# A two-layer graph attention kernel on eight cores: the residual premade with the offset, GpSimd adds and outputs, a head by chunks

## Chip, cores and metric

The kernel runs on the eight cores of one Trainium2 chip, each with 8 of the 64 graphs. The metric is the device time of the slowest core in microseconds. The median of three runs is 124.61 us (124.57 to 125.61).

## What is computed

For each graph x has 128 tokens of 384 features, adj is a 0/1 matrix of 128 x 128. Two layers follow each other, then a residual and a last normalisation, all in float32:

```
for l in 0, 1:
    m_left, m_right = h @ W_left[l].T, h @ W_right[l].T
    u_left, u_right = h @ m_left.T / sqrt(384), h @ m_right.T / sqrt(384)
    u = u_left * (upper triangle and diagonal of adj) + u_right * (upper triangle of adj).T
    e = exp(u) * adj;  attention = e / (row sum of e + 1e-10)
    ctx = attention @ (h @ W_lin[l] + b_lin[l])
    h = relu((ctx - mean) / (std + 1e-3) * ln_a[l] + ln_b[l])        # std with 383
out = layernorm(x + h)                                               # eps 1e-5
```

## The kernel before

The eight graphs of a core form two groups of four; a group's tokens (512) are the columns of a product. A batch k is one graph in one layer: k 0 to 7 are layer 0, 8 to 15 layer 1. Every float32 product is split in a high and a low half (`hi` rounded, `lo` the rest) and done as three matmuls: hi*hi, hi*lo, lo*hi (`passes`, L341). So each tensor that goes into a product costs a high half, made by ScalarE, and a low half, made by VectorE.

TensorE's order is written out by hand in its block (from L480): 17 warm-up products (L483), `project_first` (the six m tiles of group 0 in layer 0, left and right side, three output chunks each), then `linear`, `scores`, `context`, `project` and `transpose` calls. A tile of m (128 x 512) goes to a ring of three PSUM banks (the last three of `project_first` go to the context banks); ScalarE makes its high half (`m_high`, L593), VectorE its low half (`m_low`, L877), and that frees the bank. `scores(k)` needs all six m tiles of its group cleared. VectorE merges the two sides (L912), gates the scores (L920), multiplies exp by adj (L926) and makes the low half of the attention (L932). `gates(g)` (L870) prepares adj once per group; it needs adj landed.

The head is in `project_first`: chunk 0 of the input features for both sides first (x in two halves for the left side), then for each tile chunks 1 and 2 together. The weights arrive in four transfers, x of group 0 in two, and FIRST_WEIGHTS gives the order in which ScalarE (L564) and VectorE (L810) split the six chunks. The second group's x is cast by ScalarE (`second_x_high`, L574); the first of these casts stands ahead of `m_high(0, 2)`.

Layer 1 ends on VectorE: `gained` (context times ln_a, L977), `ln_scales`, `scale_offset` (times the row's scale plus ln_b, L984), `relu_residual` (max with 0 plus the residual, with the row sum, L992), `out_mean`. ScalarE squares around the mean (`out_squares`, L654), GpSimd makes variance, root and shift for pairs of batches (L1238, L1244, L1250), ScalarE writes the output (`output`, L674). Batches 12 and 13 are the last pair; 14 and 15 go one by one, their roots are ScalarE's, and the statistics of 15 are made by VectorE (`out_statistics`, L1006), as is its output (`late_output`, L1026). GpSimd otherwise only makes the roots of the layer norms (L1232). All transfers are issued by the SP queue in the written order: inputs at the start, the residual's x (`x_tok`) when the layer 1 weights have been split, outputs last (L332 to L336).

## Time and profile before

| | |
|---|---|
| median of the timed runs | 124.61 us |
| profiled execution, slowest core (core 3, die 0, clock 0.814) | span 133.6 us |
| the same execution, die 1, cores 4 to 7 | spans 120.9, 122.2, 123.0, 120.3 us |
| core 6: TensorE matmuls busy | 110.0 us (89%), 598 instructions |
| core 6: VectorE | 86.6 us (70%) |
| core 6: ScalarE | 66.3 us (54%) |
| core 6: GpSimd | 9.9 us (8%) |

The page gives the profiled execution's time as its spans; it has no other. The time of a run also holds what lies around the span of its slowest core. In this execution die 0 had a lower granted TensorE clock than die 1, so the rows below are of cores of die 1, except three groups of GpSimd's small instructions. Busy shares are averages over the span: what is to be read is where an engine stands idle and for whom.

### The profile page before, as it was taken

How to read it: one execution, taken by the hardware profiler on the slowest of the kernel's cores; microseconds unless marked ns; L12 is line 12 of the kernel's file. 1: busy time of each engine (PE TensorE's matmuls, PEld its weight loads, DVE VectorE, ACT ScalarE, POOL GpSimd, SP SyncE). 2: the span in 40 equal slices, each digit the busy share in tenths (PEclk: the TensorE clock that was granted, in tenths of full speed). 3: DMA queues.
4: the chain of work that ended last, by engine and by line, in shares of the span. 5: the costliest groups of instructions: out<-in, count | busy, mean ns of one | idle time of the engine just before them, and what ended most of it. 6: DMA issues, size and time to landing. Idle time of an engine off the chain costs nothing.

```text
span 133.6 us, 1701 instructions; the slowest of 8 cores (120.3 to 133.6 us)
## 1 busy us (share of the span) xinstructions
PE 121.9 (91%) x598; PEld 111.2 (83%) x598; DVE 87.8 (66%) x223; ACT 66.8 (50%) x138; POOL 9.8 (7%) x28
## 2 busy tenths in 40 slices
PE   6996999999999999999999999999999999999200
PEld 6965889999898889999888899999888889998100
DVE  0546646966967858195997533286697763888981
ACT  3113814544556243981155135861835355678971
POOL 2000000000020300000020200000201030060020
PEclk9998888888888888888888888888888888888865
DMA  3899999700000000700060000000000000200206
GB/s 97 198 278 334 396 332 301 181 27 0 0 2 0 5 0 2 234 2 0 0 235 5 0 0 0 0 0 0 5 0 0 2 0 0 118 0 0 118 0 236
DMA packets 3751, 10.38 MB, mean 78 GB/s; under 512 B 544, under 2 KB 1568, under 8 KB 3744
## 3 DMA queue, kind: packets, MB, share of 16 engines
q1 hardware_dynamic: 3744, 10.29, 24.4%
q8 instruction: 4, 0.07, 0.2%
q14 instruction: 3, 0.02, 0.1%
HBM read 8.72 MB, written 1.57 MB: 77 GB/s over the span
## 4 chain that ended last, share of the span: by engine, by line
PE 82%; DMA 6%; DVE 4%; ACT 3%; SPq 1%; issue 1%; DVEq 0%
PE tile L343 17%; PE tile L344 17%; PE tile L342 17%; DMA z<-w_feat_dram 6%; PE u_bank L344 5%; PE u_bank L343 5%; PE u_bank L342 5%; PE tile L355 4%; PE c_bank L355 4%; PE tile L478 2%; PE c_bank L460 2%; PE c_bank L467 2%; PE c_bank L462 2%; DVE residual L992 1%; ACT L644 1%
## 5 line engine op out<-in xcount | busy, mean ns | idle before, releaser
L593 ACT ACTIVATE m_hi<-tile 128x512 fp32r<-128x512 f32 x21 | 12.5, 596 | 27.4 <-PE tile L344 25.3
L343 PE MATMUL tile<-ht_lo,w_hi 128*128 128x512 f32 x54 | 23.4, 433 | 0.0
L344 PE MATMUL tile<-ht_hi,w_lo 128*128 128x512 f32 x54 | 23.4, 433 | 0.0
L342 PE MATMUL tile<-ht_hi,w_hi 128*128 128x512 f32 x54 | 23.4, 433 | 0.0
L877 DVE TENSOR_TENSOR m_lo<-tile,m_hi 128x512 fp32r<-128x512 f32 x21 | 14.4, 686 | 12.2 <-ACT m_hi L593 12.1
L342 PE MATMUL tile<-w_hi,ht_hi 128*128 128x384 f32 x48 | 17.7, 368 | 0.0
L344 PE MATMUL tile<-w_hi,ht_lo 128*128 128x384 f32 x48 | 17.6, 368 | 0.0
L343 PE MATMUL tile<-w_lo,ht_hi 128*128 128x384 f32 x48 | 17.6, 367 | 0.0
L342 PE MATMUL u_bank<-m_hi,ht_hi 128*128 128x256 f32 x48 | 15.0, 312 | 0.0
L343 PE MATMUL u_bank<-m_lo,ht_hi 128*128 128x256 f32 x48 | 14.6, 304 | 0.0
L344 PE MATMUL u_bank<-m_hi,ht_lo 128*128 128x256 f32 x48 | 14.6, 304 | 0.0
L344 PEld LDWEIGHTS tile<-ht_hi,w_lo 128*128 128x128 f32 x54 | 11.8, 218 | 2.4
L342 PEld LDWEIGHTS tile<-ht_hi,w_hi 128*128 128x128 f32 x54 | 11.8, 219 | 2.0
L343 PEld LDWEIGHTS tile<-ht_lo,w_hi 128*128 128x128 f32 x54 | 11.8, 218 | 2.0
L604 ACT ACTIVATE hlin_hi<-hlin 128x384 fp32r<-128x384 f32 x14 | 7.3, 523 | 11.3 <-DVE hlin L888 11.2
L888 DVE TENSOR_TENSOR hlin<-tile,bias 128x384 f32<-128x384 f32 x14 | 7.8, 554 | 4.7 <-PE tile L344 4.7
L343 PEld LDWEIGHTS tile<-w_lo,ht_hi 128*128 128x128 f32 x48 | 10.5, 219 | 0.3
L342 PEld LDWEIGHTS tile<-w_hi,ht_hi 128*128 128x128 f32 x48 | 10.5, 218 | 0.3
L344 PEld LDWEIGHTS u_bank<-m_hi,ht_lo 128*128 128x128 f32 x48 | 10.6, 221 | 0.0
L343 PEld LDWEIGHTS u_bank<-m_lo,ht_hi 128*128 128x128 f32 x48 | 10.6, 221 | 0.0
L342 PEld LDWEIGHTS u_bank<-m_hi,ht_hi 128*128 128x128 f32 x48 | 10.6, 221 | 0.0
L344 PEld LDWEIGHTS tile<-w_hi,ht_lo 128*128 128x128 f32 x48 | 10.5, 218 | 0.0
(105 smaller groups left out, 217.6 us busy)
## 6 DMA issues: line engine op xcount, KB each, us to landing
residual<-x_tok_dram SPq DMA_DIRECT2D x2, 768.0 KB, 5.0
residual<-w_feat_dram SPq DMA_DIRECT2D x2, 576.0 KB, 15.5
out_dram<-residual SPq DMA_DIRECT2D x3, 384.0 KB, 2.4
adj<-adj_pair_dram SPq DMA_DIRECT2D x2, 512.0 KB, 12.5
z<-w_feat_dram SPq DMA_DIRECT2D x2, 384.0 KB, 8.4
x_in<-x_feat_dram SPq DMA_DIRECT2D x1, 768.0 KB, 12.6
hlin<-w_feat_dram SPq DMA_DIRECT2D x1, 576.0 KB, 11.5
x_in<-w_feat_dram SPq DMA_DIRECT2D x1, 576.0 KB, 15.2
```

The source lines that it names most:

```text
L342: nc.tensor.matmul(dst, lhs_hi, rhs_hi, start=first, stop=False)
L343: nc.tensor.matmul(dst, lhs_hi, rhs_lo, start=False, stop=False)
L344: return nc.tensor.matmul(dst, lhs_lo, rhs_hi, start=False, stop=last)
L355: return nc.tensor.matmul(place(("m", 0, side * HC + oc))[:, columns], w[:, 0, side, hc, chunk(oc)], x[:, hc, columns], start=hc == 0 and ...
L460: nc.tensor.matmul(dst, att_hi[:, b], hlin_hi[:, b, :], start=True, stop=False)
L462: nc.tensor.matmul(dst, att_lo[:, b], hlin_hi[:, b, :], start=False, stop=False)
L467: nc.tensor.matmul(dst, att_hi[:, b], hlin_lo[:, b, :], start=False, stop=True)\
L478: last = nc.tensor.transpose(place(key)[:, chunk(b)], z[g][:, b, chunk(hc)], identity[:])
L593: nc.scalar.activation(m_hi[:, t % HC, t // HC, :], place(key)[:], ACT.Copy)\
L604: nc.scalar.activation(hlin_hi[:, b, 0:H], source, ACT.Copy).then_inc(hlin_hi_done, 1)
L877: nc.vector.tensor_tensor(m_lo[:, t % HC, t // HC, :], place(key)[:], m_hi[:, t % HC, t // HC, :].bitcast(F32), ALU.subtract)\
L888: nc.vector.tensor_tensor(hlin[:, place_in_group(k), :], place(key)[:, 0:H], bias[:, k // LAYER1, :], ALU.add).then_inc(tile_drained[TILE_ ...
```

## The change

With c for context times ln_a times the row's scale, and o for ln_b, relu(c + o) equals max(c, -o) + o. GpSimd makes minus o once (`negate_offset`) and adds o to the residual of each group (`raise_residual`, 128 x 1536). VectorE sums the raised residual by rows (`raised_sums`, `raised_means`); in place of `scale_offset` and `relu_residual` it has `clamp` (one instruction with its row sum); GpSimd adds the residual for batches 8 to 14 (`pool_sum`), VectorE for 15 (`add_residual`). `out_mean` joins two sums. The statistics of 15 are now a square on ScalarE. GpSimd writes outputs 12 and 13 (`pool_output`); the store of 14 is issued by ScalarE's queue. Batches 12 and 13 are no pair any more.

In the head the weights of layer 0 come in seven pieces and x of group 0 in three, in the order of use, and `project_first` finishes chunk 0 of both sides, then 1, then 2. There are 15 warm-up products. The orders of all engines are new; the diff shows their start and end.

```diff
-WARM_UP = 17
+WARM_UP = 15
...
-ACT_ROOTS = 7
+ACT_ROOTS = 8
+
+POOL_SUMS = 15
...
-FIRST_WEIGHTS = [(0, LEFT), (0, RIGHT), (1, LEFT), (2, LEFT), (1, RIGHT), (2, RIGHT)]
+FIRST_WEIGHTS = [(0, LEFT, 0, P), (0, LEFT, P, H), (0, RIGHT, 0, H), (1, LEFT, 0, H), (1, RIGHT, 0, H),
+                 (2, LEFT, 0, H), (2, RIGHT, 0, H)]
+
+
+def weights_ready(chunk, side, oc=HC - 1):
+
+    return max(i for i, (c, k, first, _) in enumerate(FIRST_WEIGHTS)
+               if c == chunk and k == side and first <= oc * P) + 1
...
+PAIRED = 12
+SPANS = [(k, k + 2) for k in range(0, PAIRED, 2)] + [(k, k + 1) for k in range(PAIRED, BATCHES)]
 FIRST_OUT_SPAN = LAYER1 // 2
...
+            def first_weights(i):
+                c, k, first, last = FIRST_WEIGHTS[i]
+                sp.dma_start(raw_w[0][k][:, c, first:last], w_feat[0, k, :, c, first:last])\
+                  .then_inc(w0_landed[i], DMA)
+
+            def first_x(c):
+                sp.dma_start(x_in[0][:, c], x_feat[0, :, c]).then_inc(x0_landed[c], DMA)
+
+            first_weights(0)
+            first_x(0)
+            first_weights(1)
+            first_weights(2)
+            first_x(1)
+            first_weights(3)
+            first_weights(4)
+            first_x(2)
+            first_weights(5)
+            first_weights(6)
...
-            for g, b in ((0, 0), (0, 2), (1, 0)):
-                sp.wait_ge(result_done, g * G + b + 2)
-                sp.dma_start(out[g, :, b:b + 2], residual[g][:, b:b + 2]).then_inc(stored, DMA)
-            sp.wait_ge(result_done, LAYER1 - 1)
-            sp.dma_start(out[1, :, 2], residual[1][:, 2]).then_inc(stored, DMA)
+            for b in (0, 2):
+                sp.wait_ge(result_done, b + 2)
+                sp.dma_start(out[0, :, b:b + 2], residual[0][:, b:b + 2]).then_inc(stored, DMA)
+            sp.wait_ge(pool_result_done, 2)
...
                 for side in (LEFT, RIGHT):
                     for oc in range(HC):
+                        pe.wait_ge(w0_hi_done, weights_ready(0, side, oc))
+                        if side == LEFT and oc == 0:
+                            for half in range(2):
+                                pe.wait_ge(x0_hi_done, half + 1)
+                                first_part(LEFT, 0, 0, 0, half)
+                        else:
+                            first_part(side, oc, 0, 0)
+                        pe.wait_ge(w0_lo_done, weights_ready(0, side, oc))
+                        first_part(side, oc, 0, 2)
+                        if oc == 0:
+                            pe.wait_ge(x0_lo_done, 1)
+                        first_part(side, oc, 0, 1)
+                for side in (LEFT, RIGHT):
+                    pe.wait_ge(w0_hi_done, weights_ready(1, side))
+                    pe.wait_ge(x0_hi_done, 3)
+                    for oc in range(HC):
+                        first_part(side, oc, 1, 0)
+                    pe.wait_ge(x0_lo_done, 2)
+                    for oc in range(HC):
+                        first_part(side, oc, 1, 1)
+                    pe.wait_ge(w0_lo_done, weights_ready(1, side))
+                    for oc in range(HC):
+                        first_part(side, oc, 1, 2)
...
             linear(0)
+            linear(2)
             linear(1)
-            linear(2)
             scores(0)
             scores(1)
+            linear(3)
             scores(2)
             scores(3)
-            linear(3)
-            context(0)
-            context(1)
             project(1, 0)
             project(1, 1)
+            context(0)
+            project(1, 2)
+            context(1)
             linear(4)
...
             linear(6)
+            project(2, 0)
             linear(7)
             context(4)
             context(5)
-            project(2, 0)
...
             def out_squares(k):
                 g, b = group(k), place_in_group(k)
                 act.wait_ge(mean_done, span_of(k) - FIRST_OUT_SPAN + 1)
+                if k < POOL_SUMS:
+                    act.wait_ge(pool_summed_done, k - LAYER1 + 1)
+                else:
+                    act.wait_ge(summed_done, k - POOL_SUMS + 1)
...
+            def store(k):
+                g, b = group(k), place_in_group(k)
+                act.wait_ge(result_done, G + 1)
+                nc.scalar.dma_start(out[g, :, b], residual[g][:, b]).then_inc(stored, DMA)
...
             first_weights_high(3)
+            first_weights_high(4)
+            first_weights_high(5)
+            first_weights_high(6)
             m_high(0, 0)
-            first_weights_high(4)
+            first_linear_high()
             m_high(0, 1)
-            first_weights_high(5)
-            first_linear_high()
-            second_x_high(0)
             m_high(0, 2)
             m_high(0, 3)
             m_high(0, 4)
+            m_high(0, 5)
             hlin_high(0)
-            m_high(0, 5)
+            second_x_high(0)
+            second_x_high(1)
             hlin_high(1)
...
             squares(14)
+            ln_root(8)
+            out_squares(12)
+            squares(15)
+            ln_root(9)
+            out_squares(13)
             output(11)
-            ln_root(7)
-            squares(15)
-            out_squares(12)
-            out_squares(13)
-            ln_root(8)
             out_squares(14)
-            output(12)
-            out_root(7)
-            output(13)
             out_root(8)
+            out_squares(15)
+            out_root(9)
             output(14)
+            store(14)
...
-            def scale_offset(k):
+            def raised_sums(g):
+                dve.wait_ge(raised_done, g + 1)
+                nc.vector.reduce_sum(raised_sum[:, g * G:(g + 1) * G], residual[g][:], axis=AXIS.X)\
+                  .then_inc(raised_sum_done, 1)
+
+            def raised_means(g):
+                dve.wait_ge(raised_sum_done, g + 1)
+                nc.vector.tensor_scalar(raised_mean[:, g * G:(g + 1) * G], raised_sum[:, g * G:(g + 1) * G],
+                                        -1.0 / H, None, ALU.mult).then_inc(raised_mean_done, 1)
+
+            def clamp(k):
+
                 zk = z[group(k)][:, place_in_group(k)]
                 dve.wait_ge(gained_done, k - LAYER1 + 1)
                 dve.wait_ge(ln_scale_done, span_of(k) + 1)
-                nc.vector.scalar_tensor_tensor(out=zk, in0=zk, scalar=ln_scale[:, k:k + 1], in1=offset[:],
-                                               op0=ALU.mult, op1=ALU.add).then_inc(offset_done, 1)
-
-            def relu_residual(k):
+                if k == LAYER1:
+                    dve.wait_ge(minus_offset_done, 1)
+                nc.vector.scalar_tensor_tensor(out=zk, in0=zk, scalar=ln_scale[:, k:k + 1], in1=minus_offset[:],
+                                               op0=ALU.mult, op1=ALU.max, accum_out=clamped_sum[:, k:k + 1])\
+                  .then_inc(clamped_done, 1)
+
+            def add_residual(k):
                 g, b = group(k), place_in_group(k)
-                dve.wait_ge(offset_done, k - LAYER1 + 1)
-                if b == 0:
-                    dve.wait_ge(residual_landed[g], DMA)
-                nc.vector.scalar_tensor_tensor(out=residual[g][:, b], in0=z[g][:, b], scalar=0.0,
-                                               in1=residual[g][:, b], op0=ALU.max, op1=ALU.add,
-                                               accum_out=out_sum[:, k:k + 1] if k < BATCHES - 1 else None)\
+                dve.wait_ge(clamped_done, k - LAYER1 + 1)
+                nc.vector.tensor_tensor(residual[g][:, b], z[g][:, b], residual[g][:, b], ALU.add)\
                   .then_inc(summed_done, 1)
 
             def out_mean(s):
                 k0, k1 = SPANS[s]
-                dve.wait_ge(summed_done, k1 - LAYER1)
-                nc.vector.tensor_scalar(minus_mean[:, k0:k1], out_sum[:, k0:k1], -1.0 / H, None, ALU.mult)\
-                  .then_inc(mean_done, 1)
-
-            def out_statistics(k):
-
-                dve.wait_ge(summed_done, k - LAYER1 + 1)
-                nc.vector.bn_stats(out_stats[:], residual[group(k)][:, place_in_group(k), :])\
-                  .then_inc(out_stats_done, 1)
-                dve.wait_ge(out_stats_done, 1)
-                nc.vector.bn_aggr(out_moments[:], out_stats[:]).then_inc(out_moments_done, 1)
+                dve.wait_ge(clamped_done, k1 - LAYER1)
+                dve.wait_ge(raised_mean_done, group(k0) + 1)
+                nc.vector.scalar_tensor_tensor(out=minus_mean[:, k0:k1], in0=clamped_sum[:, k0:k1],
+                                               scalar=-1.0 / H, in1=raised_mean[:, k0 - LAYER1:k1 - LAYER1],
+                                               op0=ALU.mult, op1=ALU.add).then_inc(mean_done, 1)
...
             first_x_high(1)
             first_x_low(0)
             first_weights_low(1)
+            first_weights_low(2)
             first_x_high(2)
+            first_x_low(1)
+            first_weights_low(3)
+            first_weights_low(4)
             first_x_high(3)
-            first_x_low(1)
+            first_weights_low(5)
+            first_weights_low(6)
             first_x_low(2)
-            first_weights_low(2)
-            first_weights_low(3)
             m_low(0, 0)
-            first_weights_low(4)
-            first_weights_low(5)
+            first_linear_low()
             m_low(0, 1)
-            first_linear_low()
+            gates(0)
+            bias_sum()
+            m_low(0, 3)
             m_low(0, 2)
-            m_low(0, 3)
             hlin_bias(0)
+            m_low(0, 5)
+            m_low(0, 4)
             second_x_low(0)
-            m_low(0, 4)
-            m_low(0, 5)
+            bias_mean()
+            second_x_low(1)
...
+            attend(9)
+            gained(12)
+            attention_low(8)
             row_eps(12)
-            gained(12)
             row_eps(13)
+            attention_low(9)
             gained(13)
-            attend(8)
             ln_scales(6)
-            attention_low(7)
-            scale_offset(12)
             hlin_low(14)
-            scale_offset(13)
-            attention_low(8)
-            relu_residual(12)
+            clamp(12)
+            ln_scales(7)
+            out_mean(6)
+            clamp(13)
             hlin_low(15)
             row_eps(14)
-            relu_residual(13)
             gained(14)
-            out_mean(6)
-            ln_scales(7)
-            scale_offset(14)
+            ln_scales(8)
+            out_mean(7)
+            clamp(14)
+            gained(15)
             row_eps(15)
-            relu_residual(14)
-            gained(15)
-            out_mean(7)
-            ln_scales(8)
-            scale_offset(15)
-            relu_residual(15)
-            out_statistics(15)
-            out_scales(7)
-            out_shifts(7)
+            ln_scales(9)
+            out_mean(8)
+            clamp(15)
+            out_mean(9)
+            add_residual(15)
             out_scales(8)
+            out_shifts(8)
+            out_scales(9)
             late_output(15)
...
+            def negate_offset():
+                pool.wait_ge(constants_set, 7)
+                pool.wait_ge(norm_consts_landed, 4 * DMA)
+                nc.gpsimd.tensor_scalar(minus_offset[:], offset[:], -1.0, None, ALU.mult)\
+                  .then_inc(minus_offset_done, 1)
+
+            def raise_residual(g):
+
+                pool.wait_ge(residual_landed[g], DMA)
+                nc.gpsimd.tensor_tensor(residual[g][:], residual[g][:],
+                                        offset[:].unsqueeze(1).to_broadcast([P, G, H]), ALU.add)\
+                  .then_inc(raised_done, 1)
+
+            def pool_sum(k):
+                g, b = group(k), place_in_group(k)
+                pool.wait_ge(clamped_done, k - LAYER1 + 1)
+                if b == 0:
+                    pool.wait_ge(raised_done, g + 1)
+                nc.gpsimd.tensor_tensor(residual[g][:, b], z[g][:, b], residual[g][:, b], ALU.add)\
+                  .then_inc(pool_summed_done, 1)
...
+            def pool_output(k):
+                g, b = group(k), place_in_group(k)
+                pool.wait_ge(out_shift_done, span_of(k) - FIRST_OUT_SPAN + 1)
+                nc.gpsimd.tensor_scalar(residual[g][:, b], residual[g][:, b], out_scale[:, k:k + 1],
+                                        out_shift[:, k:k + 1], ALU.mult, ALU.add).then_inc(pool_result_done, 1)
...
+            negate_offset()
             ln_root(0)
             ln_root(1)
+            raise_residual(0)
             ln_root(2)
+            raise_residual(1)
             ln_root(3)
             ln_root(4)
+            pool_sum(8)
             ln_root(5)
+            pool_sum(9)
             out_variance(4)
+            pool_sum(10)
+            pool_sum(11)
             out_rstd(4)
+            out_variance(5)
             out_shifts(4)
-            out_variance(5)
             out_rstd(5)
             out_shifts(5)
             ln_root(6)
+            ln_root(7)
+            pool_sum(12)
+            pool_sum(13)
             out_variance(6)
+            pool_sum(14)
+            out_variance(7)
             out_rstd(6)
+            out_rstd(7)
             out_shifts(6)
+            out_shifts(7)
+            pool_output(12)
+            pool_output(13)
```

## Rows read from the trace of the kernel before

**Rows 1.** Span and mean granted clock of each core

```profile
core 6: 123.0 us, clock 0.969
core 7: 120.3 us, clock 0.969
```

**Rows 2.** Timeline of core 6: start, us, instruction, idle before and releaser

```profile
8.30 0.97 PE L355 MATMUL c_bank<-ht_hi,w_hi 128*128 128x512 f32 x3 [0.33 <-ACT w_hi L564]
...
11.41 0.50 PE L355 MATMUL tile<-ht_hi,w_hi 128*128 128x512 f32 x1 [0.76 <-ACT w_hi L564]
...
19.78 0.34 PE L342 MATMUL tile<-w_hi,ht_hi 128*128 128x384 f32 x1
...
22.12 0.63 ACT L574 ACTIVATE ht_hi<-x_in 128x512 fp32r<-128x512 f32 x1 [5.58 <-DMA x_in<-x_feat_dram]
...
23.27 0.69 DVE L877 TENSOR_TENSOR m_lo<-tile,m_hi 128x512 fp32r<-128x512 f32 x1 [5.33 <-ACT m_hi L593]
...
23.88 0.68 DVE L877 TENSOR_TENSOR m_lo<-c_bank,m_hi 128x512 fp32r<-128x512 f32 x1
...
24.02 0.45 PE L342 MATMUL tile<-w_hi,ht_hi 128*128 128x384 f32 x1 [0.93 <-DVE m_lo L877]
...
25.69 0.28 PE L342 MATMUL u_bank<-m_hi,ht_hi 128*128 128x256 f32 x1
...
26.28 0.39 PE L342 MATMUL u_bank<-m_hi,ht_hi 128*128 128x256 f32 x1
```

**Rows 3.** Timeline of core 7, first product of the scores

```profile
23.66 0.28 PE L342 MATMUL u_bank<-m_hi,ht_hi 128*128 128x256 f32 x1
```

**Rows 4.** Core 6, window: PE, PEld, DVE, ACT, POOL busy; PEclk, DMA share, GB/s

```profile
90.00:100.00 10.00, 10.00 (x47) 8.41 (x46) 9.49 (x27) 4.70 (x13) 1.52 (x3) 1.00 0.00 1
```

**Rows 5.** Timeline of core 6, its end

```profile
112.05 0.55 DVE L992 SCALAR_TENSOR_TENSOR residual<-z,residual 128x384 f32<-128x384 f32 x1
...
112.84 0.56 DVE L898 TENSOR_TENSOR hlin_lo<-tile,hlin_hi 128x384 fp32r<-128x384 f32 x1 [0.24 <-ACT hlin_hi L604]
...
119.58 0.48 DVE L1026 TENSOR_SCALAR residual<-residual,out_moments,out_scale 128x384 f32<-128x384 f32 x1
...
120.40 0.43 SPq L336 DMA_DIRECT2D out_dram<-residual  x1
```

**Rows 6.** DMA issues of core 6: start, duration; then KB and us to landing

```profile
1.64 0.42 SPq L308 DMA_DIRECT2D z<-w_feat_dram  x1
...
5.75 0.73 SPq L315 DMA_DIRECT2D adj<-adj_pair_dram  x1
...
z<-w_feat_dram SPq DMA_DIRECT2D x1, 192.0 KB, 6.1
...
adj<-adj_pair_dram SPq DMA_DIRECT2D x1, 512.0 KB, 14.2
```

**Rows 7.** Timeline of core 6, GpSimd (POOL) and what VectorE ran beside it

```profile
43.89 0.71 DVE L870 COPY_PREDICATED adj<-triangles,adj 128x512 f32<-128x512 uint32 x1
...
44.05 1.06 POOL L1232 TENSOR_TENSOR root<-moments,half 128x2 f32<-128x2 f32 x1 [6.20 <-DVE moments L950]
...
70.15 0.69 POOL L1232 TENSOR_TENSOR root<-moments,half 128x2 f32<-128x2 f32 x1 [6.09 <-DVE moments L950]
...
99.14 0.19 POOL L1238 TENSOR_SCALAR out_var<-out_square_sum 128x2 f32<-128x2 f32 x1 [4.02 <-ACT z L654]
...
107.16 0.61 POOL L1238 TENSOR_SCALAR out_var<-out_square_sum 128x2 f32<-128x2 f32 x1 [6.79 <-ACT z L654]
...
107.17 0.55 DVE L895 TENSOR_TENSOR hlin_lo<-hlin,hlin_hi 128x384 fp32r<-128x384 f32 x1
```

**Rows 8.** Groups of GpSimd instructions, core 3: count | busy us, mean ns | idle

```profile
L1250 POOL TENSOR_TENSOR out_shift<-minus_mean,out_scale 128x2 f32<-128x2 f32 x3 | 0.6, 196 | 0.2
L1258 POOL MEMSET pick_rows<- 128x128 f32 x1 | 0.2, 205 | 0.0
...
L1256 POOL MEMSET hlin_hi<- 128x8 f32 x1 | 0.1, 106 | 0.0
```

372 lines of the change are left out of this document (174 added, 198 removed), and 9 rows, old and new, of the table TILES.

## The prediction, made before the result was known

> **What bounds the kernel now.** I read the spans by core first. The median of the timed runs is 124.61 us (124.57 to 125.61). In the profiled execution the four cores of die 0 ran at a lower granted clock than die 1, so I argue from die 1: its slowest core, core 6, spans 123.0 us at clock 0.969, the fastest, core 7, 120.3 [rows 1]. I take core 6 as the core that sets the time, and 124.61 - 123.0 = 1.6 us as what lies around its span.
>
> Next the timeline of core 6. The reader is to see where TensorE stops. It waits 0.33 us at 8.30 for the high half of the second weight chunk, 0.76 us at 11.41 for the next, and starts lin 0 at 19.78. Then it waits 0.93 us at 24.02 for a low half of an m tile. Behind that stands a DMA: ScalarE sat idle 5.58 us until 22.12 for the second group's x, and four evictions of m tiles were queued behind that instruction. VectorE sat idle 5.33 us in its turn. The scores start at 25.69 and are held up twice more by about 0.24 each (the gap ahead of 26.28 is one), so they start in effect at 26.2 [rows 2]. On core 7, where that x came earlier, they start at 23.66 [rows 3]. Between the two cores the start differs by 2.5 us with its hold-ups, the span by 2.7 [rows 1]: from there on both run the same course, TensorE without a gap up to context 15.
>
> Last the end of core 6. VectorE is the bound there: it is at 9.49 of 10 us already in the stretch from 90 to 100 [rows 4], hands the last low half to TensorE from 112.84, and works in one row up to the last output at 119.58; the last store is issued at 120.40, 2.6 us before the end [rows 5].
>
> **The change, part by part.**
>
> Head. The seven weight pieces and three x pieces carry the bytes of the old six transfers in finer order, with four more issues on the SP queue (about 0.45 us each, so 1.8 us later for each later transfer). I cost that at nothing: transfers issued at 1.64 and 5.75 took 6.1 and 14.2 us to land [rows 6], so bytes, not issues, set the landing. If this cover is gone, adjacency and x come 1.8 us later. TensorE now has chunk 0 of both sides, then chunk 1, then 2. From 8.30 (the right side of chunk 0, whose bytes in front are the same 640 KB) 45 products of 0.233 us (36 of them ran from 11.41 to 19.78) follow without the wait of 0.76 for chunks 1 and 2 together: 8.30 + 10.5 = 18.8 for lin 0, against 19.78. Two warm-up products fewer cost nothing: TensorE waits for x in any case.
>
> Now all six m tiles complete within 3.4 us of each other, and VectorE must clear them. Its new order is low half 0, the linear weights, low half 1, the gates of group 0, the bias sum, low halves 3 and 2. The gates wait for adjacency, which landed at 5.75 + 14.2 = 19.95 [rows 6]. An operation of 512 columns takes 0.69 and the next starts after 0.61 [rows 2], so I take 0.08 off each duration: gates 0.63 [rows 7], bias sum 0.47 (0.55, as other 384-column operations [rows 5]), two low halves 1.2. Tile 2 is clear at 22.3. TensorE, through with lin 0 and lin 2 (1.57 each, as lin 1 from 24.02 to 25.69 less its slow restart) at 21.9, waits 0.4 us for it, runs lin 1 until 23.9, and finds tiles 5 and 4 cleared by 23.95. The scores start at 23.9: **2.3 us earlier** than 26.2. ScalarE's cast of the second x now stands behind all six evictions and lin 0's high half, after 22.12 in any case.
>
> Middle. The sums of the raised residual are two VectorE reductions of 1536 columns (about 1.7 us each, from 0.55 for 384) in a stretch where VectorE is ahead of TensorE; TensorE has projects 1,0 and 1,1 ahead of context 0 and project 2,0 ahead of lin 7, so more work covers each chain. I cost both at 0. If the cover goes, low halves of the m tiles are late next and TensorE's three-bank ring stops.
>
> GpSimd. Its adds are not in this trace. From the two memsets, 99 ns more for 120 columns, 0.82 ns a column [rows 8]: a lower end for 384 columns is 0.5 us (one pass), I take two passes for two inputs, 0.2 + 0.63 = 0.83, and the upper end is twice that, 1.7. For 1536 columns: 1.45, 2.7, 5.4. The output form (one input) I take at 0.55. Alone these lie beside other work, as GpSimd is idle nearly always.
>
> Do they hold up VectorE? The trace shows the opposite direction. GpSimd's small variance step takes 0.19 us at 99.14 but 0.61 at 107.16, beside a VectorE subtraction with both inputs in SBUF; its root takes 0.69 at 70.15 but 1.06 at 44.05, beside the gates, which also read two SBUF tensors and end at 44.60 [rows 7]. So one blocks the other. The Trainium skill states this as a rule ("SBUF — State Buffer", section "Who interferes with whom"): a VectorE instruction with two SBUF inputs and a GpSimd one that reads SBUF exclude each other for the whole instruction, whoever came first, and one whose other input is in PSUM does not take part. In the direction that the rows show, the trace agrees with it; for a long GpSimd instruction ahead of VectorE no row here shows it. By the rule in full the sum would be that of rival A, by the rows alone that of rival D.
>
> Tail. VectorE loses the adds of 12, 13 and 14 (0.55 each [rows 5]), but 12 and 13 are no pair any more (four operations twice, some +0.5 in all), each clamp reads its accumulator (0.08) and each batch has its own mean and ln scale (+0.5). The statistics of 15 become a square on ScalarE, about even. Net 0.35 less: last output at 119.2 instead of 119.58. But outputs 12 and 13 now end GpSimd's row: add 14 after its clamp (115.6) to 116.45, variance 0.2, two roots 1.5, two shifts 0.5, two outputs 1.1: 119.9; and the SP queue issues the store of 12 and 13 ahead of that of 15, 0.38 each: 120.4. So the last issue stays at 120.4. With blocking, the mean of 12 waits about 0.5 behind add 12 and the ln step of 15 about 0.3 behind add 14 (add 13 lies beside two operations that read PSUM): VectorE +0.8, the last issue 120.9, **+0.5**. I take this value, since the rows show that the port is exclusive.
>
> Sum: 123.0 - 2.3 + 0.5 = 121.2 on core 6, plus 1.6: **122.8**.
>
> **Rivals.**
> A, the port also stops the middle. The raising add of group 0 (2.7 us) falls beside the low half of the right weights, hlin and the last low halves of project 1; blocked until it ends, VectorE clears m tile 1,5 about 0.6 us after TensorE wants it, and in the stretch 90 to 100, full at 9.49 [rows 4], four adds cost up to 0.6 more. For it: both long rows [rows 7]. Against: roots of 0.69 beside VectorE work are not always stretched, and 2.1 us of adds leave that stretch. 122.8 + 1.2 = 124.0.
> B, slower: GpSimd's adds cost the upper end, 1.7. Place: the tail, add 12 to output 13. VectorE waits 3.1 more, GpSimd's row goes from 119.9 to 123.9, the last store to 124.3 (+3.9), and a raise of 5.4 us takes some 2 from TensorE: 124.6 - 2.3 + 3.9 + 2 = 128.2. It decides from about 1.2 us an add. For: a root of two columns takes 0.69, so GpSimd is slow by the instruction. Against: a shift, which is a plain two-input operation, takes 0.20 [rows 8].
> C, the head gives nothing: later issues do push adjacency back 1.8 us, and the gates, now ahead of four low halves, hold TensorE for it: 25.7 instead of 23.9, so 122.8 + 1.8 = 124.6. For: the wait is new and six evictions are queued behind it. Against: landing went by bytes.
> D, no blocking at all and a last store at 120.0: 121.9.
>
> **Numbers.** The forecast has 0.48, A 0.14, B 0.13, C 0.15, D 0.10. The range goes from 121.5 (D with a little more from core 6's waits) to 124.9 (A and C with their bounds) and leaves out B and a little more. A measurement of this kernel tells about 1% (1.25 us) from no change. Faster by more than that, under 123.36: D and most of the forecast, 0.55. Within: A, C and the rest, 0.31. Slower: B and a piece of A, 0.14.
>
> **What would show it.** Right: lin 0 at about 18.8 and scores at about 24 on the late cores, spans of die 1 closer together; an add on GpSimd of 0.8 to 1.0; VectorE's two-input operations longer beside it. Wrong: the gates waiting for adjacency after 21; TensorE gaps in project 1 or 2; GpSimd's output 13 ending after VectorE's last output by over 1 us.

## The result, and the profile after

The changed kernel takes 129.82 us (129.38 to 130.93), measured beside 124.63 for the kernel before: a ratio of 1.044 (95% interval 1.039 to 1.049). I had forecast 122.8 with a range up to 124.9, so it went the other way. All ratios compare only executions in which neither die ran at a lower clock than the other. In the profiled execution the cores span 125.8 to 127.8 us. That leaves about 2.0 us around the slowest core, where the prediction had 1.6.

Spans of the three slowest cores of the kernel after:

```profile
core 3: 127.8 us, clock 0.958
core 4: 127.7 us, clock 0.968
core 5: 127.7 us, clock 0.952
```

I compare core 4 of after with core 6 of before, the core that I argued from [rows 1]; core 4 is within 0.1 us of the slowest. All of core 4's waits of TensorE on other engines, as the profile groups them (total, times, longest), in the kernel after:

```profile
PE u_bank L370 <- DVE m_lo L913: 2.4, 1, 2.4
PE u_bank L512 <- DVE m_lo L1072: 1.2, 1, 1.2
PE tile L383 <- DVE ht_hi L836: 1.2, 1, 1.2
PE tile L370 <- DVE m_lo L913: 1.1, 2, 0.9
PE c_bank L496 <- DVE hlin_lo L934: 0.7, 1, 0.7
PE c_bank L489 <- ACT hlin_hi L633: 0.3, 1, 0.3
```

The same list for the kernel before, core 6:

```profile
PE u_bank L483 <- DVE m_lo L1032: 1.2, 1, 1.2
PE tile L342 <- DVE m_lo L877: 0.9, 1, 0.9
PE tile L355 <- ACT w_hi L564: 0.8, 1, 0.8
PE c_bank L460 <- ACT hlin_hi L604: 0.5, 1, 0.5
PE c_bank L355 <- ACT w_hi L564: 0.3, 1, 0.3
```

Its wait for an m tile's low half is the one of the head, at 24.02. The first and the fourth row of the kernel after are new and lie in the middle of the kernel, where TensorE waited for nothing before. The timeline of core 4 of the kernel after shows what makes them:

```profile
47.65 3.47 POOL L1288 TENSOR_TENSOR residual<-residual,offset 128x1536 f32<-128x1536 f32 x1
48.11 3.03 DVE L995 SCALAR_TENSOR_TENSOR ln_den<-root,row_eps_of 128x2 f32<-128x2 f32 x1
51.45 0.68 DVE L913 TENSOR_TENSOR m_lo<-tile,m_hi 128x512 fp32r<-128x512 f32 x1
...
52.18 0.39 PE L370 MATMUL u_bank<-m_hi,ht_hi 128*128 128x256 f32 x1 [2.40 <-DVE m_lo L913]
...
66.28 3.54 POOL L1288 TENSOR_TENSOR residual<-residual,offset 128x1536 f32<-128x1536 f32 x1
67.42 2.68 DVE L962 TENSOR_TENSOR delta<-expd,adj 128x256 f32<-128x256 f32 x1
70.03 0.68 DVE L913 TENSOR_TENSOR m_lo<-tile,m_hi 128x512 fp32r<-128x512 f32 x1
...
70.76 0.50 PE L370 MATMUL tile<-ht_hi,w_hi 128*128 128x512 f32 x1 [0.93 <-DVE m_lo L913]
...
123.69 0.33 SPq L362 DMA_DIRECT2D out_dram<-residual  x1
123.93 0.41 ACTq L709 DMA_DIRECT2D out_dram<-residual  x1
124.06 0.43 SPq L364 DMA_DIRECT2D out_dram<-residual  x1
```

A VectorE step on two columns is on record for 3.03 us and ends when GpSimd's raise of the residual ends, at 51.1. The low half of m tile 1,5 is queued behind it, and TensorE waits for that ahead of its next product of `scores(4)`. Nineteen microseconds later the second raise does the same to VectorE's product of 128x256 (exp times adj), 2.68 us; the reduction that ran on VectorE just before it, from 65.76, took 1.74 us beside the same raise. GpSimd's groups on core 4 (count, busy us, mean ns) give the prices that the trace of before did not have:

```profile
L1297 POOL TENSOR_TENSOR residual<-z,residual 128x384 f32<-128x384 f32 x7 | 7.1, 1019 | 11.2 <-DVE z L1033 11.2
L1288 POOL TENSOR_TENSOR residual<-residual,offset 128x1536 f32<-128x1536 f32 x2 | 7.0, 3506 | 0.0
...
L1321 POOL TENSOR_SCALAR residual<-residual,out_scale,out_shift 128x384 f32<-128x384 f32 x2 | 1.3, 662 | 0.0
```

The span's difference, 127.7 - 123.0 = +4.7, falls into four stretches:

| stretch | before, core 6 | after, core 4 | difference |
|---|---|---|---|
| start to first product of the scores | 25.69 | 25.22 | -0.5 |
| from there to the start of context 14 | 86.08 | 90.45 | +4.4 |
| context 14 to the last issue of a store | 8.63 | 8.39 | -0.2 |
| last issue to the end of the span | 2.6 | 3.6 | +1.0 |

Of the +4.4, 3.3 are the two waits above. The last +1.0 follows three stores issued within 0.4 us.

There is a second price of the long wait. The windows of core 3 of the kernel after, 1 us each (length; busy of PE, PEld, DVE, ACT, POOL with the number of instructions; granted clock; DMA share and GB/s):

```profile
52.00:53.00 1.00, 1.00 (x8) 1.00 (x8) 0.53 (x2) 0.20 (x1) 0.00 (x0) 0.65 0.00 0
53.00:54.00 1.00, 1.00 (x6) 1.00 (x5) 0.62 (x2) 0.38 (x1) 0.00 (x0) 0.50 0.00 0
54.00:55.00 1.00, 1.00 (x7) 1.00 (x6) 0.00 (x0) 1.00 (x3) 0.00 (x0) 0.50 0.00 0
55.00:56.00 1.00, 1.00 (x8) 1.00 (x7) 0.69 (x1) 1.00 (x4) 0.00 (x0) 0.64 0.00 0
```

Behind the wait (on core 3 it ends at 50.90) the clock falls to 0.50, the 1.2 GHz level, for some 3 us. In this execution it does so on cores 3 and 5 and on no other core. From the first product of the scores to context 14 these two take 92.0 us, the six others 90.4 to 90.5: the fall costs 1.5 to 1.6 us on a core that has it. That is how core 3, whose scores started at 23.94, became the slowest, 0.1 us longer than core 4, which had no fall.

### The profile page after: what moved, and what is told of

It reads as the page before. It is cut to its first block, busy times and chain, and to the rows that moved or that the text cites. A ratio compares the mean times of both kernels' runs of the same rounds, so it can differ in the third digit from the quotient of the medians.

```text
span 127.8 us, 1737 instructions; the slowest of 8 cores (125.8 to 127.8 us)
## 1 busy us (share of the span) xinstructions
PE 112.1 (88%) x594; PEld 99.0 (77%) x594; DVE 95.0 (74%) x228; ACT 65.8 (51%) x141; POOL 28.7 (22%) x44
## 3 DMA queue, kind: packets, MB, share of 16 engines
q1 hardware_dynamic: 4176, 10.10, 25.2%
## 4 chain that ended last, share of the span: by engine, by line
PE 51%; DVE 27%; ACT 8%; issue 5%; DMA 4%; SPq 1%; POOL 0%; DVEq 0%; ACTq 0%
PE tile L370 9%; PE tile L371 9%; PE tile L372 9%; PE c_bank L383 5%; DMA z<-w_feat_dram 4%; DVE z L1033 4%; DVE m_lo L913 4%; PE u_bank L370 4%; PE u_bank L372 3%; PE u_bank L371 3%; DVE ln_den L995 3%; PE tile L383 3%; PE tile L507 3%; DVE delta L962 2%; DVE stats L983 2%
## 5 line engine op out<-in xcount | busy, mean ns | idle before, releaser
L370 PE MATMUL tile<-ht_hi,w_hi 128*128 128x512 f32 x54 | 21.4, 397 | 0.9 <-DVE m_lo L913 0.9
L371 PE MATMUL tile<-ht_lo,w_hi 128*128 128x512 f32 x54 | 21.2, 392 | 0.0
L372 PE MATMUL tile<-ht_hi,w_lo 128*128 128x512 f32 x54 | 21.2, 392 | 0.0
L370 PEld LDWEIGHTS tile<-ht_hi,w_hi 128*128 128x128 f32 x54 | 10.2, 188 | 3.4 <-DVE m_lo L913 1.4
L1276 POOL TENSOR_TENSOR root<-moments,half 128x2 f32<-128x2 f32 x4 | 4.1, 1016 | 36.2 <-DVE moments L986 36.2
L372 PEld LDWEIGHTS tile<-ht_hi,w_lo 128*128 128x128 f32 x54 | 10.1, 188 | 2.3
L371 PEld LDWEIGHTS tile<-ht_lo,w_hi 128*128 128x128 f32 x54 | 10.1, 188 | 1.8
L660 ACT ACTIVATE z<-c_bank,ln_shift,ln_scale 128x384 f32<-128x384 f32 x8 | 5.1, 668 | 9.3 <-DVE ln_shift L1005 9.3
L370 PEld LDWEIGHTS tile<-w_hi,ht_hi 128*128 128x128 f32 x48 | 9.0, 188 | 0.9 <-DVE m_lo L913 0.6
L1297 POOL TENSOR_TENSOR residual<-z,residual 128x384 f32<-128x384 f32 x7 | 7.1, 1021 | 11.2 <-DVE z L1033 11.2
```

The source lines that it names most:

```text
L370: nc.tensor.matmul(dst, lhs_hi, rhs_hi, start=first, stop=False)
L371: nc.tensor.matmul(dst, lhs_hi, rhs_lo, start=False, stop=False)
L372: return nc.tensor.matmul(dst, lhs_lo, rhs_hi, start=False, stop=last)
L660: nc.scalar.activation(z[group(k)][:, place_in_group(k), :], c_bank[k % C_BANKS][:, 0:H], ACT.Identity, bias=ln_shift[:, k:k + 1], scale=l ...
L1276: nc.gpsimd.tensor_tensor(root[:, k0:k1], source, half[:, 0:k1 - k0], ALU.pow)\
L1297: nc.gpsimd.tensor_tensor(residual[g][:, b], z[g][:, b], residual[g][:, b], ALU.add)\
```

## The experiments

Ratios are to the kernel before, measured beside each run on the same chip. The runs of this section are spread over four chips: e1, e3, e4 and e6 share one, the control, e2, e5 and e8 another, e9 to e12 a third, e13 and e14 a fourth. A difference between two runs of different chips also holds what the chips differ by; where that matters, I go by the ratios or by stretches of the traces.

**e1, raises without their length.**

```
-  tensor_tensor(residual[g][:], residual[g][:], offset[:]...broadcast([P, G, H]), ALU.add)
+  tensor_tensor(residual[g][:, 0, 0:2], residual[g][:, 0, 0:2], offset[:, 0:2], ALU.add)
```

> The kernel after the change, but GpSimd's two raises of the residual take 2 of the 1536 columns, so the offset is missing from the other 1534; every wait, sum and order stays. In the trace of the changed kernel the two raises took 3.5 us each; beside the first a step of VectorE on 128x2 took 3.03 us (0.15 elsewhere), beside the second a product of 128x256 took 2.68 us (0.42 elsewhere), and TensorE then idled 2.4 us ahead of scores 4 and 0.9 us near 70.8. Theory (the raise holds VectorE off SBUF, the low half of an m tile comes late, the three-bank ring stops): both steps are back at 0.15 and 0.42 us, both idles of TensorE are gone, and so is the fall of the granted clock to 0.50 near 53 us on core 3; the time is 3.0 to 4.5 us under the changed kernel's 129.8, so 125.3 to 126.8. Rival (TensorE waits there because of the new order of the work, and the raise only falls into that time): the idles stay at 2 us or more together and the time is 128.8 or more.

127.34 us, ratio 1.019 (1.011 to 1.027). Its trace (core 4) has the step at its normal length again:

```profile
48.24 0.19 POOL L1288 TENSOR_TENSOR residual<-residual,offset 128x2 f32<-128x2 f32 x1
48.70 0.15 DVE L995 SCALAR_TENSOR_TENSOR ln_den<-root,row_eps_of 128x2 f32<-128x2 f32 x1
```

and of its waits for low halves of m tiles in the middle only this is left:

```profile
PE tile L370 <- DVE m_lo L913: 0.2, 1, 0.2
```

Both waits are gone, the one of 2.4 us wholly and the other but for 0.2, and none of the eight cores has a stretch at 0.50 between 50 and 60. The time missed the range that I had written (125.3 to 126.8). That range was reckoned from 129.8, and in these later runs the changed kernel itself was slower, as the control shows; and other costs remain.

**Control: the changed kernel again.**

> The kernel after the change, unaltered, on the same chip as the other runs of this call, since the additions on VectorE (e3) came out at a lower granted clock (0.946) than the changed kernel's own profile (0.966), and 3.4 us slower. If GpSimd's additions are worth these 3.4 us, it is again at 129.8 and its granted clock near 0.966; if part of it was the clock, its clock is near 0.946 here and its time 131 or more.

133.09 us, ratio 1.064 (1.059 to 1.069), clock 0.929 to 0.945: the same kernel, 2% further from before. Three windows of core 6, where the wait ends at 54.11:

```profile
54.00:55.00 1.00, 0.89 (x7) 0.89 (x8) 1.00 (x4) 0.84 (x3) 0.00 (x0) 0.96 0.00 0
55.00:56.00 1.00, 1.00 (x7) 1.00 (x6) 0.50 (x1) 0.41 (x1) 0.00 (x0) 0.50 0.00 0
56.00:57.00 1.00, 1.00 (x6) 1.00 (x6) 0.52 (x2) 0.00 (x0) 0.00 (x0) 0.50 0.00 0
```

Now five cores, 0, 2, 4, 5 and 6, have the fall behind the wait (spans 129.1 to 131.1), while cores 1, 3 and 7, whose clock stays at 1.00 there, span 127.2 to 127.8. From the scores to context 14 the five take 92.4 to 92.5 us, the three 91.0 to 91.2. Part of this run's lower mean clock is a stretch at 0.81 between about 12 and 31 us. Runs of the old head (e8, e11) show it too, so it is not the change's. Against this control the raises are worth 133.1 - 127.3 = 5.8 us, or 5.6 by the ratios; from the scores to context 14 it is 92.5 against 86.9.

**e9, the wait filled with products.**

```
+  if k == G:
+      for _ in range(18):
+          matmul(score_place(k), hi[:, 0, tokens], w_hi[:, 0, LEFT, 0, 0:2 * S], ...)
```

> The kernel after the change with 18 products of 128x256 ahead of scores 4 whose results nothing reads; 18 at 0.117 us fill 2.1 of the 2.4 us that TensorE waits there for the low half of m tile 1,5, so that the first real product that waits starts at the same time. In the run of the changed kernel beside the second batch, the granted clock was 0.50 for some 3.2 us behind that wait on the three cores read, and on two of four cores in the trace that came with the result. Theory (the fall of the clock is a second price of the wait): no stretch at 0.50 between 50 and 60 us, and the time is 1.0 to 2.0 us under the 133.1 of that run, if this chip is like it. Rival (the clock would have fallen anyway, or the products delay the scores): 0.50 shows as before, and the time is 133 or more.

131.18 us, ratio 1.051 (1.043 to 1.059). That is 1.9 below the control, which ran on another chip, and 1.6 by the ratios. The products fill the wait on core 6 (timeline), and the clock stays up (window of 1 us):

```profile
48.77 2.22 PE L473 MATMUL u_bank<-w_hi,ht_hi 128*128 128x256 f32 x18
...
52.07 0.39 PE L371 MATMUL u_bank<-m_hi,ht_hi 128*128 128x256 f32 x1 [0.37 <-DVE m_lo L918]
```

```profile
54.00:55.00 1.00, 1.00 (x11) 1.00 (x10) 0.66 (x2) 0.76 (x2) 0.00 (x0) 1.00 0.00 0
```

Eleven products fit in that microsecond, where the control had six or seven at 0.50, and no core has a stretch at 0.50 between 50 and 60. The wait thus cost its own 2.4 us plus what the clock took behind it on a core with the fall. That was 1.5 to 1.9 us: 1.6 from about 3.2 us at half rate, 1.5 to 1.6 from cores with and without the fall in one execution, 1.6 to 1.9 from the times.

**e2, each raise in four pieces.**

```
-  tensor_tensor(residual[g][:], ...)                      # 1536 columns
+  for b in range(G): tensor_tensor(residual[g][:, b], residual[g][:, b], offset[:], ALU.add)
```

> The kernel after the change with each raise of the residual as four GpSimd additions of 128x384 (1.02 us each by the trace) in place of one of 128x1536 (3.5 us); nothing else moves. Theory (one GpSimd instruction holds SBUF against VectorE's steps with two SBUF operands until it ends, and VectorE gets in between two of them): the step of 128x2 that took 3.03 us takes at most 1.1, TensorE's wait ahead of scores 4 falls from 2.4 us to 1.0 or less, that near 70.8 from 0.9 to under 0.5, and the time is 1.2 to 2.5 us below the changed kernel's. Rival (pieces that follow each other hold it as one): the waits are as long as before, or longer by 4 times 1.02 against 3.5, and the time is the changed kernel's or up to 0.6 more.

129.22 us, ratio 1.033 (1.028 to 1.038): 3.9 below the control on the same chip, more than the expected 1.2 to 2.5, since the fall of the clock goes as well, on all eight cores. On core 4:

```profile
49.36 4.04 POOL L1289 TENSOR_TENSOR residual<-residual,offset 128x384 f32<-128x384 f32 x4
49.82 0.57 DVE L995 SCALAR_TENSOR_TENSOR ln_den<-root,row_eps_of 128x2 f32<-128x2 f32 x1
...
52.02 0.39 PE L370 MATMUL u_bank<-m_hi,ht_hi 128*128 128x256 f32 x1 [0.53 <-DVE m_lo L913]
```

GpSimd works longer in all (4.04), yet VectorE's step waits only to the end of one piece. So the hold lasts for one instruction, and VectorE gets in between two.

**e3, additions 8 to 14 on VectorE.** `pool_sum(k)` becomes `add_residual(k)` one or two steps behind each clamp.

> The kernel after the change, but the seven additions of z to the residual (8 to 14) run on VectorE as 128x384 additions, each one or two steps after its clamp; GpSimd keeps the raises and outputs 12 and 13. GpSimd's seven additions took 1.02 us each. Theory (they cost little beyond what VectorE would pay: stretches of the clamp from 0.61 to 1.13, of small steps from 0.15 to 0.67 and 0.92, some 1.5 us of VectorE's time in all, against 7 times about 0.44 added): within 0.6 us of 129.8, either side. Rival B of the prediction (the additions on GpSimd are what makes the tail late): 1.5 us or more faster, 128.3 or under.

133.21 us, ratio 1.066 (1.062 to 1.071). Against the 129.8 that it was written for, this looked like +3.4. Against the control (133.09, on another chip; the slowest core has the fall in both) it is no difference. So GpSimd's additions are not what makes the kernel slow. That they bring nothing is less sure. All eight cores of e3 have the fall; from the scores to context 14 they take 93.3 to 94.3 us against 92.4 to 92.5 on the control's cores with the fall, part of it a longer stretch at 0.81, and from context 14 to the end 11.4 to 11.6 against 11.8 to 12.0. What VectorE loses in the middle with the additions it wins back in part at the end, and the slowest cores of e3 started their scores about 0.7 us earlier. Without the control I would have drawn the wrong conclusion.

**e4, the new head alone, in the kernel before.**

```
+  first_weights(0); first_x(0); first_weights(1); first_weights(2); first_x(1); ...   # nine transfers
+  project_first, ScalarE's and VectorE's orders up to m tile 5 as in the change
```

> The kernel before the change with the new head alone: nine transfers of weights and x chunk by chunk in the new order, the first products chunk by chunk, ScalarE's and VectorE's steps up to m tile 5 in the new order, 15 warm-up products. From the end of the head on it is the kernel before. The prediction's step 1 holds that this is worth 2.3 us: 122.3. In the trace of the changed kernel the first scores start at 23.4 to 25.2 us (median 24.0), against 23.7 to 25.7 on cores 4 to 7 before. Theory now (x chunk 0 lands later behind the row pieces of 128 columns, TensorE idles about 1 us after its warm-ups and takes the first products at 0.43 us each on some cores, so the slowest core gains only part): 0.5 to 1.5 us faster, 123.1 to 124.1. Rival C of the prediction (the head gives nothing): 124.3 to 125.

125.12 us, ratio 1.003 (1.001 to 1.006): nothing gained. The scores start at 24.2 to 26.5 us on its eight cores (median 24.9). With the old head they start at 24.5 to 26.3 (25.2) in e8 and at 23.9 to 25.6 (24.5) in e11, on two other chips.

**e6, head and orders without the arithmetic.** Clamp, raise, reductions and GpSimd's additions go back to `scale_offset` and `relu_residual`, in the new orders.

> The kernel after the change, its head and all its new orders, but with the former arithmetic of the last part: VectorE scales and adds the offset, then takes the maximum with 0 and adds the residual with the sum beside it (two steps of 0.55 us per batch); no raise, no reductions of the raised residual, no additions on GpSimd. Outputs 12 and 13 stay on GpSimd and the stores as after. It tells what the new head, orders and outputs are worth without GpSimd's additions and raises. Theory (the loss is the raises' blocking of VectorE, 3.3 us of TensorE's waits and the clock that they cost): 124.5 to 126.0, at or slightly above the 124.6 of before, since the stores crowd at the end. Rival (the new orders themselves lose time): 127 or more.

128.22 us, ratio 1.027 (1.024 to 1.031). The rival was right: 3.4 us are lost with nothing of the arithmetic there. The nearest run is e4 (125.12), with the same head and on the same chip, and the trace splits the 3.1 us between the two: on core 6, scores to context 14 takes 88.0 against 85.9, of which about 1 us is VectorE, back on its longer row in an order made for a shorter one (waits of 0.6 for an m tile and 0.5 for an attention's low half). The stretch from context 14 to the end takes 12.0 against 11.0.

**e8 and e11, the arithmetic in the old orders.** The kernel before, with clamp, additions on GpSimd, and raises in pieces from about 69 to 77 us, where VectorE mostly reads PSUM tiles. e11 then moves one reduction:

```
-  gate_scores... raised_sums(1)  raised_means(0)  attend(4)     # e8
+  hlin_bias(12)  raised_sums(1)  merge_sides(6)  gate_scores(6)  raised_means(1)   # e11
```

> The kernel before the change (its head, its orders, its outputs and stores) with the new arithmetic alone: maximum with minus offset on VectorE, residual raised by the offset on GpSimd, additions 8 to 14 on GpSimd, addition 15 on VectorE. The raises go in four pieces of 128x384 each behind the fourth root (about 71 to 79 us), where VectorE mostly reads PSUM tiles; the two reductions of the raised residual stand where VectorE idled 2.4 and 1.7 us. Theory (the arithmetic itself costs little where the raises hold up nothing, since VectorE gives up seven steps of 0.55 us and gets stretches of 0.5 us or less back): within 0.7 us of the 124.7 of before, either side. Rival A (the blocking follows the additions wherever they stand): 126 or more. Rival B (a gain, VectorE's relief shortens the tail): 124.0 or less.

> The run with the old orders and the new arithmetic (126.39), with the second sum over the raised residual moved from ahead of the deltas of batches 8 and 9 to behind bias 12, where VectorE idled 1.6 us, and its mean step behind scores 6. In that run contexts 8 and 9 came 1.2 us later than in the run with the head alone, and nothing else did. Theory (that reduction stood on the path, and the arithmetic with late raises costs nothing else, but gains nothing either): 124.8 to 125.5, from the start of the second transposes to context 14 some 34.3 us again in place of 35.5. Rival A (GpSimd's additions cost that time): 126 or more. Rival B (the relief of VectorE now shows): under 124.3, and then it beats the kernel before.

e8: 126.39, ratio 1.012 (1.009 to 1.015). e11: 125.27, ratio 1.004 (0.999 to 1.010). e8's time lies in the range of its rival A, but e11 keeps every addition of GpSimd's and loses most of the excess. From the second transposes to context 14, e8 took 35.5 us and e11 34.3, as before the change. The reduction that I had costed at nothing cost 1.2 us where it stood ahead of something that the contexts wait for. In e11 (core 3) the other of the two reductions lies beside the raises:

```profile
68.71 7.83 POOL L1264 TENSOR_TENSOR residual<-residual,offset 128x384 f32<-128x384 f32 x8
68.78 0.96 DVE L969 SCALAR_TENSOR_TENSOR ln_den<-root,row_eps_of 128x2 f32<-128x2 f32 x1 [0.23 <-POOL root L1251]
...
73.89 0.69 DVE L887 TENSOR_TENSOR m_lo<-tile,m_hi 128x512 fp32r<-128x512 f32 x1 [1.23 <-ACT m_hi L602]
74.54 0.56 DVE L898 TENSOR_TENSOR hlin<-tile,bias 128x384 f32<-128x384 f32 x1
75.01 1.74 DVE L992 TENSOR_REDUCE raised_sum<-residual 128x4 f32<-128x1536 f32 x1
```

The step with two SBUF operands is stretched (0.96 for 0.15). Those with one operand in PSUM (0.69, 0.56) and the reduction with one operand (1.74, as in e1 without a raise beside it) are not. With the reduction's cost out of the way, the new arithmetic still gains nothing. Up to context 14 TensorE takes as long as before (85.5 us from the scores, on cores 1 and 3 of e11 as on core 7 of before). From context 14 to the last issue it is 8.34 against 8.62, and from there to the end of the span 2.6 to 2.8 against 2.4 to 2.6, which takes most of that back.

**e10, no reductions,** on top of e1: they read 2 columns per batch.

> As the run with raises of two columns (127.34), and VectorE's two sums over the raised residual (128x1536 each, 1.74 us) read 2 columns per batch in place of 384, so the mean is wrong. The prediction costed the two at nothing. In that run's trace TensorE waits only 0.2 us for low halves of m tiles. Theory (covered): the time is 127.0 to 127.6. Rival (VectorE is late with its row by what they take): 125.5 or less.

127.39 us, ratio 1.022 (1.015 to 1.028), against e1's 1.019: in the changed kernel's own place the two reductions are covered by other work.

**e5, outputs 12 and 13 back on ScalarE.**

```
-  pool_output(12)  pool_output(13)      act: output(14)  store(14)
+  act: output(12)  output(13)  output(14)      sp: stores of 12 and 13, then 14, then 15
```

> The kernel after the change with the last outputs as before it: outputs 12 and 13 on ScalarE just ahead of output 14, stored by SyncE's queue as soon as both are there, output 14 stored by SyncE too; nothing on GpSimd after the shifts. From the start of context 14 to the end of the span the traces show 11.0 to 11.2 us on the undisturbed cores of the kernel before and with the head alone, and 11.8 to 12.2 in every kernel with outputs 12 and 13 on GpSimd. Theory (that 0.9 us is GpSimd's two outputs of 1.3 us and three stores that are issued within 0.4 us): the stretch is 11.0 to 11.3 again and the time is 0.6 to 1.2 us below the changed kernel's. Rival (two more outputs of 0.6 us put on ScalarE delay output 14 as much): no change within 0.3 us.

133.60 us, ratio 1.069 (1.064 to 1.073): 0.5 above the control on the same chip, which neither range had. Theory and rival each held for a half. From the last issue to the end of the span it takes 2.8 us on core 4 (127.07 to 129.9), against 3.5 in the control. But the three outputs now stand in a row of 1.89 us behind the square of 15, and context 14 to the last issue takes 9.9 instead of 8.4.

**e13, the store of 12 and 13 made small,** on top of e1 (`out[1, :, 0:2, 0:32]`).

> As the run with raises of two columns (127.34), and the store of outputs 12 and 13 carries 32 of the 384 columns of each (32 KB in place of 384), so the rest of the two is not stored; everything else, its place and waits too, is as there. In that run the last store is issued at 120.78 on core 4 and the span ends 3.7 us later, against 2.5 to 2.6 in the kernel before, where 384 KB go out more than 1 us ahead of the last 192. Theory (the three late stores share the DMA engines): the stretch falls to 2.4 to 2.8 us and the time to 126.2 to 126.7. Rival (it is what the end of the program takes with one store on ScalarE's queue): 3.4 us or more again, 127.0 to 127.6.

125.48 us, ratio 1.008 (1.005 to 1.011) against e1's 1.019. Core 4:

```profile
119.02 0.39 SPq L362 DMA_DIRECT2D out_dram<-residual  x1
119.45 0.47 SPq L364 DMA_DIRECT2D out_dram<-residual  x1
```

The span ends at 122.2, so 2.75 after the last issue, as the theory had it, against 3.7 in e1; that is 0.9 of the 1.9 us between the two times. The time is below the expected range. The traces put the rest on the stretch at 0.81, which no core of this run shows: linear 0 to scores takes 4.7 to 4.8 on its cores, against 5.2 to 5.3 in e1, and scores to context 14 86.5 to 86.6 against 86.8 to 87.7.

**e12, low half of hlin 15 ahead of clamp 13,** on top of e1.

> As the run with raises of two columns (127.34), with the low half of hlin 15 one step earlier on VectorE, ahead of clamp 13 in place of behind it. In that run's trace TensorE waits 0.71 us in context 15 for this low half, which stood behind a step of 128x1 that took 0.92 us (0.16 elsewhere) beside GpSimd's addition 12, and behind clamp 13 (0.60). Theory (the new order and the stretched step set the start of the tail): that wait falls to under 0.2 and the time is 0.4 to 0.8 us lower, 126.6 to 126.9. Rival (clamp 13 and with it addition 13 on GpSimd come 0.5 later, and this is what counts): no change within 0.3 us.

127.75 us, ratio 1.024 (1.021 to 1.028): the theory missed. It is 0.4 slower than e1, and than e10 on the same chip. TensorE's wait does fall:

```profile
PE c_bank L496 <- DVE hlin_lo L934: 0.2, 1, 0.2
```

But from the start of context 14, clamp 13 begins 1.6 us later instead of 1.15, and clamp 15 5.7 instead of 5.2. The row of clamps and additions sets the end, not TensorE's last product.

**e14, x issued first, in the kernel before.** The first two transfers are exchanged.

> The kernel before the change with its first two transfers exchanged: chunk 0 of x (256 KB) ahead of chunk 0 of the left weights (192 KB). Nothing else differs. Theory (x's landing and its cast set TensorE's first product, up to 1 us behind the warm-ups, but the later chunks of weights and their casts set the end of the head, so the head is not moved by it): within 0.4 us of before, either side; the first product moves by up to 0.6 us and linear 0 stays at 19 to 21 us. Rival (the first product sets the head, product by product): 0.5 to 1.0 us faster, and then it beats the kernel before.

125.10 us, ratio 1.003 (1.000 to 1.006). The first product moves to 5.8 to 6.6 us, and linear 0 starts at 19.6 to 21.6, where the old head had 19.2 to 20.9 in e8. The time stays within the 0.4 us of the theory, so in the old head the first product's time is not what sets the end.

## Why the prediction was wrong, point by point

**Middle and GpSimd's raise: the step that failed.** I costed the middle at 0, and the port at +0.5 in the tail alone. Both raises held up VectorE's next step with two SBUF inputs until they ended. That stopped TensorE for 2.40 us, where `scores(4)` needs the low half of tile 1,5, and for 0.93 us, where a product needs a free bank of the ring. e1 takes both away. Without the fall of the clock, scores to context 14 takes 90.4 us with the raises (core 4 of after) and 86.5 without (core 4 of e13): 3.9 us, 3.3 of them these waits.

Two errors stand behind it. The raise was taken at 2.7 us and took 3.5. And the blocking, of which [rows 7] showed only the direction VectorE on GpSimd, was put into the sum for the tail and left out of it for the middle. Rival A named the very tile (1,5) and the very cause, at 0.6 us for it and 0.14 chance. Its size was off by four. Of the missing 1.8 us, 0.8 are the raise's own length; the other 1.0 is where it stood. The prediction gave its start no time. It came at 47.65, and VectorE ran into it at 48.11, 1.7 us before TensorE stopped, with only three small steps ahead of that low half. Rival A in full made 124.0, so it too was far from 129.8.

For a long GpSimd instruction ahead of VectorE the trace now speaks: 3.03 and 2.68 us. The Trainium skill ("SBUF — State Buffer", section "Who interferes with whom") calls the shared port pair an exclusive lock and states that a VectorE instruction with two SBUF inputs contends with a GpSimd instruction that reads SBUF. It also states that a reduction never contends on Trainium2. The trace agrees with both (1.74 beside a raise, 1.74 without one in e1).

**The clock: not in the sum at all.** Behind the 2.4 us in which TensorE did nothing the granted clock fell to 0.50 for some 3 us, on two of eight cores in one execution, on five in the control, and on all eight in e3 and e5, which keep the wait. It costs 1.5 to 1.9 on a core that has it. In the first execution it hit two cores that had started early, and the time hardly felt it. It is part of why the same kernel measured 1.044 and then 1.064: the control's slowest core (6) is 3.4 us longer than core 4 of the first execution, 1.5 of it by a later start of the scores and 2.0 from there to context 14. A term for "what does an idle of this length cost beside itself" was missing.

**Head: rival C, which had 0.15, came true in size (0, not -2.3), but not by its mechanism.** The gates held up little: on core 4 they ran without a gap behind the low half of an m tile, on core 2 they waited 0.49 us for adjacency. From linear 0 to the scores the cores take 4.7 to 5.0 us, where the forecast had 5.1. What went wrong lies ahead of linear 0, and it differs by core. Chunk 0 of x landed later on most cores, so that TensorE's first product came at 5.6 to 5.9 on cores 0, 2, 4, 6 and 7 (4.55 on the other three), against 5.0 to 5.5 on all cores before. That alone did no harm: cores 0 and 2 are among the late ones and have the earliest linear 0 of all, 18.6 and 18.5, where the forecast of 18.8 did hold. The three early cores then waited for high halves of the weights and came to 18.9 to 19.3. On cores 4, 6 and 7 products ran at half rate, on core 4 of the kernel after:

```profile
5.93 0.77 PE L383 MATMUL tile<-ht_hi,w_hi 128*128 128x256 f32 x2 [1.18 <-DVE ht_hi L836]
6.50 0.63 PE L383 MATMUL tile<-ht_hi,w_lo 128*128 128x512 f32 x1
6.92 0.64 PE L383 MATMUL tile<-ht_lo,w_hi 128*128 128x512 f32 x1
```

From one start to the next it is 0.43 us until 9.92, against 0.23 on core 0: nine products, 1.8 us. Linear 0 came at 20.43 there. My base of "8.30 and 45 products" took the best course for all. The two warm-ups fewer, costed at nothing, are not needed for the half rate: e14 has the old 17, and its cores 3, 4, 6 and 7 show it too, here core 4 (three products of 512 columns in 1.48 us, against 0.85 on its core 0):

```profile
6.55 1.62 PE L355 MATMUL tile<-ht_hi,w_hi 128*128 128x256 f32 x6 [1.37 <-DVE ht_hi L800]
7.97 1.48 PE L355 MATMUL tile<-ht_hi,w_lo 128*128 128x512 f32 x3
```

On these cores a gap of 0.8 to 1.4 us lies between the warm-ups and the first product. But other cores of the two kernels had gaps of 0.6 to 1.3 us and then ran at the full rate, so what decides stays open.

**Tail.** The forecast had the last issue 0.5 us later; from context 14 to it the kernel after takes 8.39 against 8.63, so 0.2 less. The two stretches that I named are there (the mean of 12 takes 0.92 for 0.16 beside addition 12, the ln step of 15 0.46 for 0.15). Still VectorE's last output starts 7.9 us behind context 14, as before (7.8), and its store no longer queues 0.3 us behind another. (GpSimd's row in the prediction adds up to 119.75 and not to 119.9; the +0.5 of the sum came from VectorE's row.) What I left out is behind the last issue. GpSimd's row and VectorE's end together, so 768 KB leave in three stores within 0.4 us, and the last takes 3.2 us to land. I had taken the 2.6 us of [rows 5] as fixed. e13 shows the 0.9.

**Additions.** 0.83 forecast, 1.02 measured, short of the 1.2 from which rival B would have decided. The change is slower by another mechanism, and e3 without the additions on GpSimd is no faster. The output form, 0.55 forecast, took 0.66.

**What stays open.** Scores to context 14 takes 86.5 in e13 (core 4) against 85.5 in e14 (core 4), with like clocks and no raise. 0.34 of it is a gap before linear 12, with a wait of 0.19 for the low half of an m tile in it; the rest is spread in pieces under 0.2 us over the new order, and no run separates them.

Together, for the +4.7 us of span between the two cores compared: 3.9 the raises, about 1 the orders, about 1 the stores, less 0.2 in the row of the tail, 0.5 in the start of the scores, and 0.6 for hold-ups that core 6 of before had behind that start (86.1 us to context 14, where core 7 took 85.5). The rest of the +5.2 in the time lies around the spans. No version here beats the kernel before; e11 comes to 1.004.

## What to carry to other kernels

Before work is moved to an idle GpSimd, ask what VectorE does beside it. In these traces a VectorE step with two SBUF operands waited for the end of the GpSimd addition that it met, however short it was itself, and whatever stood behind it in VectorE's order waited too. So cut such work into pieces, and place them where VectorE reads PSUM. Relief for an engine that nobody waits for gains nothing, while each new stop of the bound engine is paid in full, and can be paid again through its clock. When a kernel's own time differs between two chips, measure a control on the chip of the variants before reading a difference.
